# Self-attention of a four-layer block: the three bfloat16 parts of queries and keys stored once and loaded in runs, and the projection work around the first attention unit put in another order

**Profiler page.** How to read it: one execution, slowest core, us unless ns; L and a number is a source line. 1 busy time by engine, 2 the same in 40 slices (tenths; PEclk the granted TensorE clock), 3 DMA queues, 4 the chain that set the end, 5 groups by cost and what they waited for, 6 DMA issues and landing times.

```text
span 860.0 us, 19333 instructions; the slowest of 8 cores (849.6 to 860.0 us)
## 1 busy us (share of the span) xinstructions
PE 688.2 (80%) x7653; PEld 387.2 (45%) x7653; DVE 614.0 (71%) x1529; ACT 490.1 (57%) x796; POOL 315.5 (37%) x353
## 2 busy tenths in 40 slices
PE   0177899999998887888787777877886877878897
PEld 0152344544443354566443345423533553545654
DVE  6856899999997487788686887778974626654442
ACT  3762678887887615588823575425662262527351
POOL 4839540003903054578436654270191422000000
PEclk9998999999999988999998788979997999588956
DMA  9318871000000350000201010466005004010000
GB/s 210 96 50 213 264 232 43 3 3 2 3 2 3 83 129 1 2 1 2 64 0 42 1 64 14 119 202 191 2 2 135 34 1 109 1 46 2 1 1 14
DMA packets 26323, 51.28 MB, mean 60 GB/s; under 512 B 3994, under 2 KB 15642, under 8 KB 25306
## 3 DMA queue, kind: packets, MB, share of 16 engines
q1 hardware_dynamic: 26234, 50.06, 21.1%
HBM read 37.97 MB, written 12.08 MB: 58 GB/s over the span
## 4 chain that ended last, share of the span: by engine, by line
PE 37%; DVE 25%; POOL 10%; issue 10%; ACT 7%; DVEq 4%; POOLq 4%; DMA 2%; SPq 0%; ACTq 0%
PE ps L1572 8%; DVE mx L2305 8%; PE ps L1411 5%; PE ps L1644 5%; PE ps L1734 2%; POOL xs L904 2%; DVE arena L2407 2%; ACT weights L712 2%; PE ps L1603 2%; POOL arena L1043 2%; PE ps L1960 2%; PE ps L1442 1%; PE ps L1653 1%; PE ps L1626 1%; PE ps L1910 1%
## 5 line engine op out<-in xcount | busy, mean ns | idle before, releaser
L2305 DVE TENSOR_REDUCE mx<-ps 128x1 f32<-128x1024 f32 x160 | 192.7, 1216 | 24.8 <-PE ps L1572 23.5
L1231 ACT ACTIVATE work<-ps 128x512 f32<-128x512 f32 x320 | 183.2, 592 | 36.7 <-PE ps L1572 28.2
L1572 PE MATMUL ps<-arena 112*32 112x512 bf16 (+1 forms) x2816 | 182.4, 368 | 14.0 <-DVE mx L2305 8.2
L1411 PE MATMUL ps<-ident 128*128 128x512 bf16 (+1 forms) x384 | 110.9, 416 | 15.5 <-DVE attn L2349 4.2
L1572 PEld LDWEIGHTS ps<-arena 112*32 112x32 bf16 x2816 | 71.6, 96 | 93.6 <-DVE mx L2305 18.6
L1644 PE MATMUL ps<-work,values 128*32 128x256 f32 (+2 forms) x1344 | 111.1, 397 | 1.1 <-issue 1.0
L1411 PEld LDWEIGHTS ps<-ident 128*128 128x128 bf16 x384 | 37.9, 105 | 70.1 <-issue 38.0
L1249 ACT ACTIVATE arena<-ps 2x512 bf16<-2x512 bf16 (+2 forms) x44 | 30.6, 696 | 56.7 <-PE ps L1603 56.6
L1062 POOL TENSOR_TENSOR arena<-arena,mx 128x1232 f32<-128x1232 f32 x20 | 44.8, 2242 | 39.8 <-DVEq L2410 38.9
L1116 ACT ACTIVATE work<-work,magic,rs 128x288 f32<-128x288 f32 x36 | 19.6, 616 | 67.9 <-DVE rs L2144 67.9
L1644 PEld LDWEIGHTS ps<-work,values 128*32 128x32 f32 (+2 forms) x1344 | 42.6, 113 | 29.7 <-issue 6.4
(11 more groups left out here) (257 smaller groups left out, 1341.8 us busy)
## 6 DMA issues: line engine op xcount, KB each, us to landing
arena<-self_stacks_dram SPq DMA_DIRECT2D x6, 1344.0 KB, 9.4
self_stacks_dram<-int_mem SPq DMA_DIRECT2D x30, 216.0 KB
arena<-in_wrows_dram SPq DMA_DIRECT2D x5, 648.0 KB, 8.8
stk<-in_wrows_dram SPq DMA_DIRECT2D x5, 648.0 KB, 12.2
bias_row<-in_bias_dram SPq DMA_DIRECT2D x2, 1584.0 KB, 11.7
arena<-in_wctxT_dram SPq DMA_DIRECT2D x2, 1296.0 KB, 8.1
arena<-self_stacks_dram SPq DMA_DIRECT2D x3, 672.0 KB, 8.2
self_stacks_dram<-stk SPq DMA_DIRECT2D x12, 144.0 KB
```

What stands on the lines that cost most here:

```text
L1231: act.activation(probs[0:kn, slot, half * 512:(half + 1) * 512], ps[0:kn, half, :], ACT.Exp).then_inc(at.exp_done, 1)
L1411: pe.matmul(ps[:, b, 0:width], ident[:, :], ident[:, :].unsqueeze(1).to_broadcast([P, width // P, P]), start=True, stop=True)
L1572: ins = pe.matmul(dst[c:c + 32], weights[:, c:c + 32], moving, start=True, stop=True, skip_group_check=True)
L2305: dve.tensor_reduce(mx[:, j, i, 0:1], src, AX.X, ALU.max).then_inc(at.pass1_free, 1)
```

**Old kernel.**

| | before |
|---|---|
| median of 3 runs | 862.70 us (858.61 to 862.83) |
| the profiled execution | 861.91 us |
| its span, slowest core (core 1) | 860.0 us; the cores 849.6 to 860.0 us |
| granted TensorE clock of the cores | 0.908 to 0.929 |
| busy: TensorE, VectorE, ScalarE, GpSimd | 80%, 71%, 57%, 37% |
| DMA | 51.28 MB, mean 60 GB/s |
| chain of waits: TensorE, VectorE, GpSimd, issue, ScalarE | 37%, 25%, 10%, 10%, 7% |
| row maxima of the first passes, L2305 | 160 of 1216 ns, 8% of the chain |
| self-attention scores, L1572 | 2816 matmuls of 368 ns, 8% of the chain |
| `keep_clock`, L1411 | 384 matmuls of 416 ns, 5% of the chain |

**Reference program.**

```python
# B, N, C, H = 2, 1024, 288, 16; D = C // H = 18; both quantized layers alike
h = layer_norm(x, ln1_g, ln1_b, 1e-06)
q8, s, sm = quant_act(h)                      # per token: scale s, integers q8
q = quant_linear(q8, s, sm, wq1, bq1).reshape(b, n, H, D)
k = quant_linear(q8, s, sm, wk1, bk1).reshape(b, n, H, D)
v = quant_linear(q8, s, sm, wv1, bv1).reshape(b, n, H, D)
logits = jnp.einsum('bqhd,bkhd->bhqk', q, k) / jnp.sqrt(D)
p = jax.nn.softmax(logits, axis=-1)
a = jnp.einsum('bhqk,bkhd->bqhd', p, v)
# ... output projection, cross-attention, feed-forward; layers 3 and 4
```

**Modification.** The parts go to DRAM once each (3 stores for each of queries and keys of a group where there were 6), and the loads take slots of one head range in runs of one to three parts. The 4 constant rows lie apart and are stored once. In layer 0 the first group's fourth block (the second half of the queries) is split after the other three; the load for head 0 takes only the first half of the queries, and the first pass waits for the second half at its fifth tile. The group 2 projections and value tiles 4 to 7 are issued between the tiles of unit 0's first pass, where a short `keep_clock` stood; the 8 `keep_clock` matmuls ahead of attention go, and after attention layer 1 issues 2 instead of 10. Group 1 of layer 0 is split by ScalarE and GpSimd together; GpSimd starts on group 2, and on the last values, when attention units say that their maxima are done; ScalarE scales value tiles 4 to 7 in layer 0 and all in layer 1, where VectorE did.

```diff
-LOADS = ((0, 0, 1), (0, 1, 4), (1, 4, 10), (2, 10, 16))
-SLOTS_K = ((0, 3, 5), (1, 4), (2,))
-SLOTS_Q = ((0, 1, 2), (3, 4), (5,))
+HI, MID, LOW = 0, 1, 2
+RUNS = (((0, HI, 2), (2, HI, 2), (4, HI, 1), (5, LOW, 1)), ((3, HI, 2), (5, HI, 1), (0, HI, 3)))
...
-                for slot in (SLOTS_K, SLOTS_Q)[which][part]:
-                    dst = rows_of[MR + slot * D:MR + (slot + 1) * D].rearrange("r (h n) -> (r h) n", n=rows_of.shape[1] * D // group_rows(g))
-                    sp.dma_start(dst, self_part(l, g, which, part)).then_inc(sp_self.stored[which], 16)
...
+            def load_runs(l, g, a, b, which, late, signal, cols=slice(None)):
+                h0, h1 = HEAD_GROUPS[g]
+                rows_of = part_rows(l, g, which).rearrange("(r h) n -> r h n", h=h1 - h0)
+                for slot, first, n in RUNS[which]:
+                    if (first + n > LOW) == late:
+                        dst = stack_of(l, which)[MR + slot * D:MR + (slot + n) * D, a:b, cols]
+                        sp.dma_start(dst, rows_of[first * D:(first + n) * D, a - h0:b - h0, cols]).then_inc(signal, 16)
+
+            def store_part(l, g, which, part, pieces_made, cols=slice(None)):
+                sp.wait_ge(*(sp_self.hi, sp_self.mid, sp_self.low)[part].after(l, g, pieces_made))
+                n = group_rows(g)
+                sp.dma_start(part_rows(l, g, which)[part * n:(part + 1) * n, cols], self_part(l, g, which, part)[:, cols])\
+                    .then_inc(sp_self.late if part == LOW else sp_self.early, 16)
...
+            def build_first_stacks(l):
+                halves = [slice(k * S // 2, (k + 1) * S // 2) for k in range(2)]
+                loads = sp_self.loads
+                for which in (KEYS, QUERIES):
+                    load_constants(l, 0, 4, which, loads.first)
+                for part in (HI, MID, LOW):
+                    store_part(l, 0, KEYS, part, 2)
+                    store_part(l, 0, QUERIES, part, 3, slice(None) if l else halves[0])
+                if l:
+                    load_group(1, 0, 0, 4, False, loads.first)
+                    return
+                load_group(0, 0, 0, 1, False, loads.first, halves[0])
+                for part in (HI, MID, LOW):
+                    store_part(0, 0, QUERIES, part, 4, halves[1])
+                sp.wait_ge(sp_self.early, 16 * LAST_STORES[0])
+                sp.wait_ge(sp_self.late, 16 * LAST_STORES[1])
+                for late in (False, True):
+                    load_runs(0, 0, 0, 1, QUERIES, late, loads.third, halves[1])
+                for which in (KEYS, QUERIES):
+                    for late in (False, True):
+                        load_runs(0, 0, 1, 4, which, late, loads.rest)
...
             def split_first_layer():   # GpSimd
...
+                pool.wait_ge(at_self.parts_ready, 1)
+                pool.wait_ge(sw_loaded[0], 16)
+                scale_values(0, range(4, NT))
+                add_value_bias(0, range(4, NT))
+
+                pool.wait_ge(at_self.parts_ready, 2)
+                for which in (KEYS, QUERIES):
+                    scale_tokens(2, which)
...
             def split_first_layer():   # ScalarE
+                second, third = blocks[0][4:8], blocks[0][8:12]
+                split_first_group(0, blocks[0][0:3])
+                scale_columns(second[0:3])
+                split_first_group(0, blocks[0][3:4])
+                scale_columns(second[3:4])
                 for which in (KEYS, QUERIES):
+                    hi_of_second_group(which)
+                for which in (KEYS, QUERIES):
+                    act.wait_ge(*sp_self.left.after(0, 1, which + 1))
+                    mid_of(0, 1, which)
+                    scale_columns(third[2 * which:2 * which + 2])
+                scale_values(0, range(4, NT))
...
             def project_self(l):       # TensorE
...
-                for t in range(2, NT):
-                    values_of_tile(t)
-                for g in (1, 2):
-                    evacuated(g, QUERIES)
-                pe.wait_ge(sp_self.v_scaled, (l + 1) * NT)
-                keep_clock(8, 6)
...
+            def project_beside(l, step):
+                if l == 0:
+                    if step == 0:
+                        columns_scaled(4)
+                        value_evacuated(0, 2)
+                    if step == 1:
+                        group_blocks(0, 2, KEYS)
+                    if step == 2:
+                        value_evacuated(0, 3)
+                        group_blocks(0, 2, QUERIES)
+                    if step == 4:
+                        columns_scaled(6)
+                        value_tiles(0, range(4, 6))
+                    if step == 5:
+                        columns_scaled(8)
+                        value_tiles(0, range(6, NT))
+                else:
+                    if step == 1:
+                        value_evacuated(1, 1)
+                        value_tiles(1, range(4, 6))
+                    if step == 3:
+                        value_evacuated(1, 3)
+                        value_tiles(1, range(6, NT))
+                if step == NT - 1:
+                    value_evacuated(l, NT - 1)
...
-                        for k in first_head_of_load(h) if t == 0 else ():
-                            pe.wait_ge(sp_self.loaded[k], 2 * 16 * (layer + 1))
+                        if (layer, h, t) in sp_self.loads.before:
+                            pe.wait_ge(*sp_self.loads.before[layer, h, t])
...
                 for u, st in first:
                     pass1(u, st)
                     if KT > 2:
-                        keep_clock(1, 0, 256)
+                        project_beside(layer, st)
...
-                keep_clock((2, 10)[l], 6)
+                keep_clock(2, 6)
```

More of the change, by code:

```diff
@@ L801, in build_stacks @@
[L801 to L805, removed]
+                    sp.wait_ge(sp_self.late, 16 * LATE_STORES[l, g])
+                load_group(l, g, *HEAD_GROUPS[g], True, (sp_self.loads.second, sp_self.loads.third)[g - 1])
             for g in range(NA):
@@ L972, in split_first_layer @@
             def split_first_layer():
-                pool.wait_ge(*sp_self.low.after(0, 0, nb0[0]))
                 for which in (KEYS, QUERIES):
-                    pool.wait_ge(sp_self.z_ready, x_count(0, 1, which) - nb0[0])
-                    x = self_x(0, 1, which)
-                    pool.tensor_tensor(x, x, self_scale[0:group_rows(1), :], ALU.mult)
+                    scale_tokens(1, which).then_inc(sp_self.scaled.of_group(0, 1), 1)
+                add_value_bias(0, range(1))
+                for which in (KEYS, QUERIES):
+                    pool.wait_ge(*sp_self.hi.after(0, 1, which + 1))
+                    leftover(0, 1, which).then_inc(sp_self.left.of_group(0, 1), 1)
@@ new lines, in split_first_layer @@
+                add_value_bias(0, range(1, 3))
+                for which in (KEYS, QUERIES):
+                    pool.wait_ge(*sp_self.mid.after(0, 1, which + 1))
+                    low_part(0, 1, which)
+                add_value_bias(0, range(3, 4))
+                pool.wait_ge(at_self.parts_ready, 1)
[3 more added lines that the diff above has]
+                pool.wait_ge(at_self.parts_ready, 2)
@@ new lines, in split_first_layer @@
+                    add_self_bias(0, 2, which)
+                pool.drain()
+                pool.wait_ge(at_self.parts_ready, 3)
+                pool.wait_ge(sp_self.early, 16 * EARLY_STORES[0, 1])
+                for which in (KEYS, QUERIES):
+                    pool.tensor_copy(self_part(0, 2, which, 0), self_x(0, 2, which)).then_inc(sp_self.hi.of_group(0, 2), 1)
+                pool.drain()
+                for which in (KEYS, QUERIES):
+                    leftover(0, 2, which)
+                    pool.drain()
+                    if which == QUERIES:
+                        pool.wait_ge(at_self.parts_ready, 4)
+                    pool.tensor_copy(self_part(0, 2, which, 1), self_x(0, 2, which)).then_inc(sp_self.mid.of_group(0, 2), 1)
+                    pool.drain()
+                    pool.wait_ge(sp_self.late, 16 * (LATE_STORES[0, 1] + which))
+                    low_part(0, 2, which)
@@ new lines, in spread_self_scales, with self_block, evacuated @@
+                if t == NT - 1:
+                    ins.then_inc(sp_self.scale_mm, 1)
+            def self_block(l, b):
+                for c in range(CT):
+                    k = KQ if c == CT - 1 else KC
+                    ins = pe.matmul(ps[0:b.rows, b.bank, 0:b.cols.stop - b.cols.start], w1T[0:k, c, b.weights],
+                                    dims(q8T[0:k, c, b.tiles], "p t n -> p (t n)"), start=(c == 0), stop=(c == CT - 1))
+                ins.then_inc(sp_self.block_mm, 1)
+            def evacuated(l, g, which):
+                if g and l == 0:
+                    pe.wait_ge(sp_self.z_ready, x_count(0, g, which) - nb0[0])
+                else:
+                    pe.wait_ge(sp_self.x_ready, x_count(l, g, which))
```

(76 more changed lines are left out.)

241 lines of the change are left out of this document (125 added, 116 removed).

**Outcome.** The kernel now needs 1.0% less time.

The changed kernel takes 853.25 us (median of 4 runs, 848.00 to 854.65) where the kernel before took 862.77 us (858.61 to 863.01) on the same chip: a ratio of 0.9895, 95% interval 0.9863 to 0.9927, that is faster by 0.7 to 1.4%.

A forecast was written before the change was run, and what follows sets the result against it. Attention was held to wait for the first stacks from DRAM and TensorE's projections, its units then pacing themselves. Taking 3.5, 3 and 3.5 us from 862.7 gave 852.7, rounded to 853 us, between 846 and 861.

The forecast's parts named there:

- three gains: Time saved in layer 0 (3.5 us), in layer 1 (3 us) and by removing clock matmuls after attention (3.5 us).
- First pass of layer 0 starts 4 us earlier, 1.5 us back, 1 us from less GpSimd work: net 3.5.: Layer 0: fewer stores and a smaller load start attention 4 us earlier; late queries return 1.5, less GpSimd work gives 1.
- the give-back: Layer 0, unit 0's first pass: the second half of the queries arrives late, so 1.5 us are lost again.
- time won ahead of unit 0 moves everything behind it: Start of attention where the change acts: units then pace themselves, so an earlier start is kept by everything after it.
- Layer 1: start 5 us earlier, 2 us back: net 3.: Layer 1: TensorE freed at about 563, loads set the start at about 566, 5 us earlier; late value tiles return 2.
- The late value tiles: Layer 1: value tiles scaled late by ScalarE hold the end of the first pass and the first products, 2 us back.
- Eight of ten clock matmuls go: 3.5 us.: After attention: ten clock matmuls stand on the chain for 4.43 us; removing eight saves 3.5 us.
- The rival, a lower clock as unit 0 begins, 868 us.: Both layers: TensorE idles between first-pass tiles, its clock drops, unit 0 takes some 7 us longer; near 868 us; slower: 0.10.

**Why the time came out as predicted, and the steps that did not.**

The time was predicted at 853 us from three gains, 3.5 us in layer 0, 3 us in layer 1 and 3.5 us from the clock matmuls after attention; it was measured at 853.25 us (862.77 before, ratio 0.9895 [0.9863, 0.9927]). The sum was right by coincidence. Of the three gains 1.3 us are left when the third layer is reached in the profiled execution, and the rest comes from a stretch that the prediction did not look at.

**The main cause.** The gain is the clock of TensorE in the last attention, which the change did not edit. There the granted clock sat at its lower level, 1.2 GHz, for 34.1 us on six of eight cores before, and for 3.4 to 6.8 us after. About 8.5 of the 9.8 us by which the profiled executions' cores ended earlier on the mean arise in the last two layers, whose code is unchanged. One narrow clock matmul (a matmul that only keeps the clock up) per first-pass tile of the last attention, with the self-attention left as it was, gave the whole gain (851.51 us, ratio 0.9907 [0.9873, 0.9940]). The same in the changed kernel took 850.90 us, ratio 0.9888 [0.9856, 0.9920], which cannot be told apart from it. Only the mean over the cores shows some 3 us that are the change's own (844.2 us with both, 847.2 with the clock matmul alone, 853.3 before).

What couples the edit to this clock is mostly the number of VectorE instructions. In the kernel before, VectorE stops for 0.43 us ahead of its 1852nd recorded instruction, in the hand-over of the third layer's result to TensorE. The change has 13 fewer ahead of that hand-over, and no stop is seen at it (0.18 us from addition to transpose, 0.63 to 0.67 before). Thirteen instructions that do nothing useful, put back into the changed kernel, brought the stop and the long low stretches back (859.88 us, ratio 0.9956 [0.9931, 0.9981]), and four of them put into the kernel before took both away (855.91 us, ratio 0.9934 [0.9910, 0.9958]). Each moved the ratio by 0.6 to 0.7 points, where the change moves it by 1.05. Thirteen put into the kernel before changed nothing (863.88 us, ratio 1.0006 [0.9975, 1.0037]): the stop had only moved to another instruction of the same chain, 10 us earlier.

How the stop sets the length of the low stretch is argued from the order in time. The stretch was 6.8 us long where the clock fell at most 0.18 us ahead of the ninth first-pass maximum, and nearly always 13.7 or 34.1 us where it fell 0.38 us or more ahead of it. No run moved the fall of the clock by itself.

The Trainium skill, "Runtime: NRT & Kernel Launch", section "Instruction fetch mechanics", says that engines refill their instruction memory in blocks of 256 instructions by a DMA queue of their own and that the cost of crossing a boundary is "mostly hidden". The places fit this: VectorE's stop lies 7 x 256 recorded instructions behind an earlier one, and TensorE's stops in layer 0 lie 256 and 6 x 256 apart. But here the crossing is not hidden: 0.43 us on a chain where VectorE waits for nothing else. No run changed the fetch itself.

The Trainium skill, "TensorE: Matmul & The Clock Gate", Part 1, says that the lower clock is the default and that activity releases it. The run with the narrow clock matmuls agrees: the low stretch went from 34.1 to 3.4 us.

**"First pass of layer 0 starts 4 us earlier, 1.5 us back, 1 us from less GpSimd work: net 3.5."** The start was under-estimated (the first maximum comes 7.0 us earlier) and the give-back too: TensorE's moved projections, 2.8 us twice at a reduced clock, lengthen unit 0's first pass, which leaves 3.6 us after unit 0. The step that failed is the premise that "time won ahead of unit 0 moves everything behind it". At unit 3 the lead was 1.2 us and at unit 6 gone (+0.2 us). Between units 2 and 3 TensorE stands for 3.5 to 4.8 us on every core, and the clock goes low behind it. With layer 0's last weight load issued behind the stack loads the stop left that place on seven of eight cores (2.16 us on the other), and smaller ones of 1.5 to 2.3 us came with the weights. The changed kernel's stack loads come in a bunch with 1.3 MB of weights behind them, and the window of 110 to 122 us of core 1 shows the clock at 0.72 with the DMA engines at 63%:

```profile
110.00:122.00 12.00, 10.44 (x135) 6.13 (x138) 6.74 (x7) 6.56 (x13) 7.38 (x4) 0.72 0.63 163
```

That the stop is an instruction fetch kept waiting by these loads fits the trace: on every core a 16 KB packet of the instruction queue starts during the stop and lands 1.5 to 1.7 us before TensorE resumes. But it is argued, not shown. The 1.4 us lost between units 3 and 6 fall between units 5 and 6 (13.6 us for a step of 12.2), at full clock; stops of 0.6 to 0.9 us are seen there on four cores, and the rest stays unexplained.

**"Layer 1: start 5 us earlier, 2 us back: net 3."** The start was 4.5 us earlier, of which 0.8 us was brought along, so 3.7 for 5. All of it was given back, not 2 us of it. The late value tiles were only part of it (unit 0 done: 3.1 us ahead). The missing term seems to be the loads: TensorE idled 6.69 us for the first and again 1.21 us inside unit 0 on core 1 (4.8 to 6.7 and 0.5 to 2.4 us over the cores), with the clock at 0.75 in the window of 580 to 590 us that had been at 1.00 (0.66 to 1.00 over the cores, 1.00 on all before), and one unit later the lead was 0.8 us. Core 1 of the kernel before, then of the changed one:

```profile
580.00:590.00 10.00, 7.66 (x121) 3.39 (x123) 6.82 (x11) 5.25 (x8) 0.73 (x2) 1.00 0.82 257
```

```profile
580.00:590.00 10.00, 7.00 (x77) 3.29 (x77) 5.21 (x8) 3.98 (x5) 7.59 (x11) 0.75 0.59 158
```

No run isolated this; it is read from the two traces.

**"Eight of ten clock matmuls go: 3.5 us."** They were on the chain and they went, but with this edit alone the kernel took 861.21 us, ratio 1.0003 [0.9984, 1.0022], and its cores passed that part 0.5 us faster. The weight transposes behind them ran at the lower clock at first and took 8.7 us where they had taken 7.0. The step that failed is to count clock matmuls at their full duration, without what the clock gives back behind them.

**The rival, a lower clock as unit 0 begins, 868 us.** The clock does go low there (0.69 in core 1's window of 566 to 580 us, 0.80 before), but over the cores the mean of that window is 0.86, and it was 0.87 before, so a lower clock there was not new. What the rival feared for layers 0 and 1, a lower clock that costs several microseconds, was there in the last layer of the kernel before, where the prediction did not look, and it went away.

**What to carry to other kernels.**

When a change wins, check where: line up fixed points of both traces on all cores, and if the gain arises in code that was not edited, look at the granted clock there and at gaps whose length does not depend on data. Before crediting an edit, repair that stretch by itself in the kernel before (here one narrow matmul per first-pass tile took 861.9 us to 851.5, ratio 0.9907) and see what of the gain remains. And a clock matmul on the chain isn't worth its duration, nor is an earlier start worth its lead, until what runs behind it has been read at the clock and with the transfers that it will meet.

**What the runs showed of the hardware that was not expected.**

- VectorE stopped for about 0.43 us at one place in its instruction stream, ahead of the 1852nd recorded instruction (7 x 256 behind the 60th, where it stopped as well), on all eight cores, and the stop followed the count of instructions, not the code: 13 instructions more ahead of it moved it onto another one (0.43 us, "issue"), 4 more hid it behind a wait of 1.12 us, and 13 back in the changed kernel made it reappear (hand-over of 0.63 to 0.67 us instead of 0.18).
- A shift of less than half a microsecond between the work and the fall of the clock went with 34.1 us or 6.8 us of the same work at 1.2 GHz; the stretches seen were 3.4, 6.8, 10.2, 13.7 and 34.1 us long. It was worth 5 to 8 us of 863.
- TensorE stopped for 3.5 to 4.8 us in the middle of a score tile, waiting for no semaphore, on every core, while seven stack loads and 1.3 MB of weights were in flight; with the weights' load behind the later stack loads it did not stop there on seven cores. The place was the same on all of them, ahead of the 1212th recorded instruction of TensorE, and further stops stood 256 ahead of it and 6 x 256 behind it.
